# A new order for the stretch between the MLP and the expert blocks

## Chip, cores and metric
One core of one Trainium2 chip. The metric is the device time of one execution of the whole kernel, in microseconds (us), as the median of several runs.

## What is computed
Two layers on x of 2 batches x 512 tokens x 256 features: (1) causal attention with 32 query and 8 key heads and sign-quantised weights; (2) a gated MLP, 256 to 1024 and back, with a Hadamard transform folded into its second weight; (3) a time-mixing block: each token is mixed with its predecessor three times (key, value, receptance), projected, and scanned over time; (4) a mixture of experts: 32 experts of width 96, 4 for each token, and a shared gated expert of width 704. After each part its output is normalised, added to the residual, and normalised again for the next part.

```
# part 3, per feature, over time            # part 4, per token
t = max(u + k_t, w)                         probs = softmax(x @ gate_w); top 4, renormalised
a = exp(-w-t)*a + exp(u+k_t-t)*v_t          out = sum_e c_e * (silu(x@wg_e) * (x@wu_e)) @ wd_e
b = exp(-w-t)*b + exp(u+k_t-t)              shared = (silu(x@sg) * (x@su)) @ sd
wkv = a / b                                 out += sigmoid(x@seg) * shared
z = (wkv * r) @ Wo + bo
```

## The kernel before
Tokens lie as 8 tiles of 128 rows (4 for each batch: `TPB`); products use transposed columns (`cols_hi`, `cols_lo`), each value split in two parts so that three matmul passes give full precision. Everything is unrolled: each of the five engines has its own instruction list, written out by hand, and goes through it strictly in order. Semaphores (`wait_ge`, `then_inc`) join the lists; a wait holds back all that stands behind it on that engine. There is no planner.

The parts are numbered 0 (attention), 1 (MLP), 2 (time mixing), 3 (experts). For each part and batch VectorE (DVE) does `out_stats(part, b)` (statistics of the product in PSUM), POOL a `power` (the inverse root), DVE `out_apply` (scale, add the residual, statistics of the sum), POOL another `power`, and then the rows of the next part are written: `in_apply` (four tiles on DVE), or `in_shift` with `in_half` on DVE and `apply_rows` on ScalarE (ACT). TensorE (PE) transposes the rows.

The MLP is 16 units (u = 0 to 15, 8 for each batch) and the shared expert 12 (units 16 to 27, `shared_up(s)` is unit 16 + s). A unit: PE up product (12 matmuls in two banks of PSUM, banks 0 and 1 for even u, 2 and 3 for odd), ACT silu, DVE gate (`mlp_gate`, hf), ACT high part (h_hi), DVE low part (`hidden_low`, h_lo), PE down product (12 matmuls). PE runs the up of unit u + 1 ahead of the down of unit u. Batch 0's mixing is threaded through units 9 to 15. Then come, for each batch: mixes (ACT `mix`, DVE `mixed`, ACT `m_hi`, POOL `mix_low`), three projections (keys, values, receptances), on ACT exponentials, on DVE `scan`, on ACT `rough_inverse` (log and exp), on DVE `quotient`, the low part `wkv_low`, and on PE `mix_out`. After part 2 follows routing: PE `logits_of`, ACT `copy_logits`, PE `logit_rows`, DVE `route_top`, PE `ranks`, DVE `route_places` (the destination of each token), and POOL `scatter` (16 indirect DMAs for each batch, one for each tile and choice). Batch 1's destinations need batch 0's. SyncE (SP) queues the loads: the chunks of the shared weights, `wgu` half 1 after the last receptances, `wd` after the last `wkv_low`, `wgu` half 0 after the last `mix_out`, and the blocks' rows after all 32 scatters. The blocks of the experts follow, on PE from the end of `shared_down(11)`. POOL also makes the low parts of six weight chunks (`chunk_low`), ahead of the scatters in its list.

In PSUM, batch 1's keys, values and receptances all use banks 6 and 7 one after the other, and batch 0's use 4 and 5; batch 0's `mix_out` uses 4 and 5 as well. A value or receptance product therefore waits until the one before it has been read (`k_read`, `v_read`). For batch 1 ACT reads the keys in `exponents`, after a switch of its function table.

## Times and profile before
| | us |
|---|---|
| median of 3 runs (540.21 to 543.6) | 541.52 |
| the profiled execution | 539.05 |
| its span, first to last instruction | 537.2 |
| PE busy / DVE / ACT / POOL | 439.8 / 336.6 / 279.0 / 237.7 |
| mean granted TensorE clock | 0.917 of full |

Busy times are sums over the span. "remote" as a releaser is an engine's wait whose end the profile can put to no instruction of this core. L lines are the kernel's.

### The profile page before, as it was taken

The numbers are of one execution on the slowest core, as the hardware profiler recorded it, in microseconds if no ns is written. First come the engines' busy times: TensorE is split into PE (matmuls) and PEld (weight loads), VectorE is DVE, ScalarE is ACT, GpSimd is POOL, SyncE is SP. The second block draws the span as 40 slices with busy tenths as digits, with TensorE's granted clock in tenths as the row PEclk, the third lists the DMA queues.
The fourth block names the chain that finished last, engine by engine and source line by source line (L and its number), as shares of the span: only waits on it lengthen the run. The fifth ranks groups of instructions, "written<-read, shape, count | busy, mean of one in ns | idle before, by whom it ended". The sixth has DMA issues, their size and how long they took to land.

```text
span 537.2 us, 10007 instructions
## 1 busy us (share of the span) xinstructions
PE 439.8 (82%) x3396; PEld 300.5 (56%) x3396; DVE 336.6 (63%) x851; ACT 279.0 (52%) x554; POOL 237.7 (44%) x322
## 2 busy tenths in 40 slices
PE   7987999999998799879883376987768999999744
PEld 3764455455454588767653253875656555555343
DVE  5977588787863666465699479835513544554336
ACT  7646677777766625248542865233503445554402
POOL 7874453554853207023023722471560255554600
PEclk9968999999998999979986678897998999999968
DMA  8445253111100594000000019994121344344182
GB/s 225 122 110 158 71 152 117 46 46 28 49 7 2 183 337 124 0 1 1 1 1 29 0 39 271 208 314 127 62 102 42 103 143 124 110 120 120 51 308 88
DMA packets 51674, 55.63 MB, mean 104 GB/s; under 512 B 10080, under 2 KB 42729, under 8 KB 51624
## 3 DMA queue, kind: packets, MB, share of 16 engines
q1 hardware_dynamic: 47176, 46.26, 31.4%
q0 software_dynamic: 4448, 8.73, 4.9%
q8 instruction: 28, 0.46, 0.3%
q14 instruction: 22, 0.18, 0.1%
HBM read 35.22 MB, written 21.73 MB: 106 GB/s over the span
## 4 chain that ended last, share of the span: by engine, by line
PE 49%; DVE 20%; issue 10%; SPq 7%; ACT 6%; DMA 5%; another core or an unknown queue 2%; POOL 1%; POOLq 0%; DVEq 0%; ACTq 0%
PE ps L2474 6%; PE ps L2190 5%; PE ps L2240 5%; PE ps L2455 4%; PE ps L2169 4%; PE ps L2228 4%; PE ps L2230 4%; PE ps L2229 3%; PE ps L2499 3%; PE ps L2148 2%; SPq L564 2%; DVE st L1036 2%; PE ps L2373 2%; DMA max_parts_scratch<-m_cols 2%
## 5 line engine op out<-in xcount | busy, mean ns | idle before, releaser
L1769 ACT ACTIVATE probs<-ps 128x512 f32<-128x512 f32 x160 | 87.0, 597 | 34.9 <-PE ps L2169 33.6
L1137 DVE TENSOR_REDUCE negm<-ps 128x2 f32<-128x1024 f32 (+1 forms) x64 | 67.4, 1080 | 14.2 <-PE ps L2158 13.9
L901 POOL DMA_INDIRECT y_slots_scratch<-yblk,ids x48 | 47.3, 986 | 62.4 <-ACT yblk L1992 25.6
L2190 PE MATMUL ps<-probs,v_all 128*32 128x128 f32 (+3 forms) x512 | 48.4, 453 | 2.0 <-DVE att L1165 1.5
L2148 PE MATMUL ps<-k_all,q_ring 64*128 64x512 f32 (+3 forms) x256 | 46.7, 376 | 2.9 <-DMA q_ring<-q_ring 1.4
L712 POOL TENSOR_TENSOR rstd<-ve,halfneg 128x4 f32<-128x4 f32 x15 | 15.8, 1054 | 74.9 <-DVE ve L1052 20.7
L2169 PE MATMUL ps<-q_ring,k_all 64*128 64x512 f32 (+3 forms) x256 | 40.2, 370 | 10.0 <-ACT probs L1769 6.3
L1805 ACT CAST h_hi<-hf 128x512 fp32r<-128x512 f32 x28 | 17.4, 620 | 58.9 <-DVE hf L1195 51.6
L1532 DVE COPY xcol<-ps 128x256 f32<-128x256 f32 x48 | 20.2, 422 | 42.7 <-PE ps L2455 38.4
L1195 DVE TENSOR_TENSOR hf<-sg,ps 128x512 f32<-128x512 f32 x28 | 19.2, 686 | 43.4 <-remote 17.1
L2169 PEld LDWEIGHTS ps<-q_ring,k_all 64*128 64x128 f32 x256 | 20.7, 186 | 43.4 <-ACT probs L1769 33.9
L869 POOL DMA_INDIRECT x_sorted_scratch<-rows,dest x32 | 32.3, 1010 | 23.8 <-DVE dest L1453 14.5
L2474 PE MATMUL ps<-wgu,xcol 128*64 x188 | 40.6, 339 | 0.0
L762 POOL TENSOR_SCALAR_AFFINE_SELECT probs<-probs 128x512 f32<-128x512 f32 x64 | 40.0, 638 | 0.0
L1140 DVE TENSOR_REDUCE negm<-ps 128x4 f32<-128x1024 f32 (+1 forms) x32 | 30.4, 959 | 14.5 <-PE ps L2158 14.5
L1799 ACT ACTIVATE sg<-ps 128x512 f32<-128x512 f32 x28 | 16.7, 595 | 35.0 <-PE ps L2230 35.0
L2148 PEld LDWEIGHTS ps<-k_all,q_ring 64*128 64x128 f32 x256 | 25.3, 194 | 8.4 <-issue 4.4
L2154 PE MATMUL ps<-hide_cols,identb 64*128 64x128 bf16 x128 | 29.9, 234 | 0.0
L2154 PE MATMUL ps<-hide_swap,swapped 64*128 64x128 bf16 x128 | 29.9, 234 | 0.0
L1984 ACT ACTIVATE gb<-ps 128x96 f32<-128x96 f32 x48 | 12.1, 253 | 33.4 <-PE ps L2476 20.8
L1204 DVE TENSOR_TENSOR h_lo<-hf,h_hi 128x512 fp32r<-128x512 f32 x28 | 20.5, 732 | 13.7 <-ACT h_hi L1805 10.3
L2499 PE MATMUL ps<-wd,hcol 96*64 x94 | 28.2, 381 | 0.0
(367 smaller groups left out, 1364.6 us busy)
## 6 DMA issues: line engine op xcount, KB each, us to landing
x_sorted_scratch<-pad SPq DMA_DIRECT2D x6, 1072.0 KB, 12.3
xblk<-x_sorted_scratch SPq DMA_DIRECT2D x96, 67.0 KB
wgu<-in_moe_w SPq DMA_DIRECT2D x4, 1536.0 KB
ycomb<-y_slots_scratch SPq DMA_DIRECT2D x8, 512.0 KB, 6.9
q_ring<-q_parts_scratch SPq DMA_DIRECT2D x60, 64.0 KB
wd<-in_moe_w SPq DMA_DIRECT2D x1, 3072.0 KB
sraw<-in_moe_w SPq DMA_DIRECT2D x6, 384.0 KB, 3.2
q_parts_scratch<-qparts SPq DMA_DIRECT2D x4, 512.0 KB, 5.4
```

Source lines behind the costliest of these rows:

```text
L762: pool.affine_select(out=tiles, in_=tiles, compare_op=ALU.is_ge, fill=0.0, base=0, pattern=[[0, GQ], [1, P]], channel_multiplier=-1).then_ ...
L869: pool.indirect_dma_start(out=x_sorted, out_offset=bass.IndirectOffsetOnAxis(ap=dest[:, u, j:j + 1], axis=0), in_=rows[:, u, :], in_offset ...
L901: pool.indirect_dma_start(out=y_slots, out_offset=bass.IndirectOffsetOnAxis(ap=ids[:, i:i + 1], axis=0), in_=yblk[:, i % YR, :], in_offset ...
L1137: dve.tensor_reduce(negm[:, par, :, hp, qt], pair_of, AX.X, ALU.max, negate=True).then_inc(s1_read, 1)
L1140: dve.tensor_reduce(negm[:, par, :, :, qt], pair_of.rearrange("p a (h t) -> p a h t", h=nh), AX.X, ALU.max, negate=True).then_inc(s1_read, 1)
L1769: act.activation(probs[:, par, u, :], ps[:, col_unit(g, u), :], ACT.Exp)\
L2148: pe.matmul(ps[:, u % 2 * 2 + rg, end - w:end], q_ring[lane(rg, 64), g % QRING, h0 + h, qt * P:(qt + 1) * P], k_all[lane(rg, 64), g * T:g ...
L2154: pe.matmul(ps[:, u % 2 * 2 + rg, end - P:end], own[lane(rg, 64), :], masks[lane(rg, 64), :], start=False, stop=False)
L2169: mm = pe.matmul(ps[:, col_unit(g, 2 * p + rg), c:c + w], k_all[lane(rg, 64), g * T + kt * P:g * T + (kt + 1) * P], q_ring[lane(rg, 64), g ...
L2190: mm = pe.matmul(ps[32 * h:32 * h + 32, 7, kt * P:T], v_all[:, (g * TPB + kt) * 32:(g * TPB + kt + 1) * 32], probs[:, g % 2, un, c:c + T - ...
L2474: pe.matmul(up[half(0)], cols[:, half(0)], free, start=k == 0, stop=k == DC - 1)
L2499: pe.matmul(ps[half(0), 4 + i % 2, 0:D], hcol[0:F, i % 2, half(0)], free, start=True, stop=True)
```

## The change
It moves work on all five engines between unit 7 of the MLP and unit 23, without altering what is computed. Batch 0's statistics and rows come one and two units later. `z_bank` gives batch 0's `mix_out` banks 0 and 1, and `value_bank` batch 1's values banks 2 and 3; the waits follow. `quotient` loses its first step to `residual`. Batch 1's `mix_low` goes from POOL to DVE. `in_half` takes a part. On ACT `mixes` is cut into `mix_parts` (the products) and `mix_highs` (the silu and high parts), `exponents` into `read_keys` (the two Relu of each half) and `exponents(m)`; the bodies stay. All three engines take batch 1's quotients after several units and batch 0's routing. The diff, without those cuts and with indentation shortened:

```diff
@@ -459,6 +459,14 @@
     return 4 + (2 * CU * g + u) % 3
+def mix_low(eng, b, q):
+    for k in range(DC):
+        eng.wait_ge(mix_hi, (3 * b + q) * DC + k + 1)
+        eng.tensor_tensor(m_lo[:, q, k, :], mixed[:, (3 * b + q) % 2, k, :],
+                          m_hi[:, q, k, :].bitcast(F32), ALU.subtract)\
+            .then_inc(mix_lo, 1)
 def wkv_low(eng, b, m):
     eng.wait_ge(wkv_hi, 2 * b + m + 1)
@@ -485,12 +493,18 @@
 NORMS = [(0, 0), (0, 1), (1, 0), (1, 1), (2, 0), (2, 1), (3, 0), (3, 1)]
+SHIFTS = [(1, 1), (2, 0), (2, 1)]
 POWERS = [(0, 0, 0), (0, 0, 1), (0, 1, 0), (0, 1, 1), (1, 0, 0), (1, 0, 1), (1, 1, 0),
           (1, 1, 1), (2, 0, 0), (2, 0, 1), (2, 1, 0), (2, 1, 1), (3, 0, 0), (3, 1, 0)]
 def z_bank(part, b):
-    return 2 if part == 0 and b == 0 else 4 if part == 3 else 4 + 2 * b
+    if b == 0 and part % 2 == 0:
+        return 2 - part
+    return 4 if part == 3 else 4 + 2 * b
+def value_bank(b):
+    return 2 if b == 1 else 4
 def z_tile(part, b, t):
@@ -874,26 +880,24 @@
     power(6)
     power(7)
     for q in range(3):
-        mix_low(0, q)
+        mix_low(pool, 0, q)
     wkv_low(pool, 0, 0)
+    power(8)
     wkv_low(pool, 0, 1)
-    power(8)
     power(9)
+    pool.wait_ge(rows_ready, 4 * TPB)
+    chunk_low(0)
+    chunk_low(1)
     power(10)
-    chunk_low(0)
     power(11)
-    mix_low(1, 0)
-    mix_low(1, 1)
-    mix_low(1, 2)
-    chunk_low(1)
-    chunk_low(2)
-    for c in range(3, SHARED):
+    for c in range(2, SHARED):
         chunk_low(c)
     pool.wait_ge(s_sorted, 6 * 16)
+    scatter(0)
     power(12)
-    scatter(0)
+    scatter(1)
     power(13)
-    for u in range(1, TILES):
+    for u in range(2, TILES):
         scatter(u)
     for i in range(BLOCKS):
         pool.wait_ge(ids_ready, i + 1)
@@ -1090,11 +1094,12 @@
         dve.scalar_tensor_tensor(nmr[:, h], mv[:, h, 0], -1.0, rstd[:, h],
                                  ALU.mult, ALU.mult).then_inc(nmr_ready, 1)
-    def in_half(b):
-        dve.wait_ge(nmr_ready, b + 1)
+    def in_half(part, b):
+        new = (xb, xa)[part % 2]
+        dve.wait_ge(nmr_ready, SHIFTS.index((part, b)) + 1)
         for t in range(b * TPB, b * TPB + TPB // 2):
-            dve.tensor_scalar(rows[:, t, 0:D], xb[:, t, :], rstd[:, t:t + 1],
+            dve.tensor_scalar(rows[:, t, 0:D], new[:, t, :], rstd[:, t:t + 1],
                               nmr[:, t:t + 1], ALU.mult, ALU.add).then_inc(rows_ready, 1)
     def in_apply(part, b):
@@ -1234,7 +1239,7 @@
         dve.wait_ge(gain_done, 2 * b + m + 1)
         dve.wait_ge(proj_v, 2 * b + m + 1)
-        dve.scalar_tensor_tensor(num[:, m, :], ps[:, 4 + 2 * b + m, :],
+        dve.scalar_tensor_tensor(num[:, m, :], ps[:, value_bank(b) + m, :],
                                  vec[:, BV, m:m + 1], gain[:, m, :], ALU.add,
                                  ALU.mult).then_inc(v_read, 1)
         if b >= 1:
@@ -1245,13 +1250,15 @@
         chain.step(dve.tensor_tensor_scan(num[:, m, :], decay[:, m, :], num[:, m, :],
                                           0.0, ALU.mult, ALU.add))
-    def quotient(b, m):
+    def residual(b, m):
         dve.wait_ge(inv_ready, 2 * b + m + 1)
         chain.settle()
         chain.step(dve.scalar_tensor_tensor(
             decay[:, m, :], den[:, m, :], -1.0, gain[:, m, :], ALU.mult, ALU.mult))
+    def quotient(b, m):
         chain.step(dve.tensor_tensor(num[:, m, :], num[:, m, :], gain[:, m, :],
                                      ALU.mult))
         chain.settle()
@@ -1305,13 +1312,14 @@
             in_apply(0, 1)
         if u == 5:
             split_low(1, 1)
-        if u == HC - 1:
+        if u == HC:
             out_stats(1, 0)
-        if u == HC:
+        if u == HC + 1:
             out_apply(1, 0)
+        if u == HC + 2:
             in_apply(1, 0)
-        if 9 <= u < 12:
-            mixes(0, u - 9)
+        if 11 <= u < 14:
+            mixes(0, u - 11)
         if u == 12:
             first_keys()
@@ -1322,13 +1330,14 @@
     mlp_gate(B * HC - 1)
     scan(0, 1)
     hidden_low(B * HC - 1)
+    residual(0, 0)
     quotient(0, 0)
+    residual(0, 1)
+    out_stats(1, 1)
     quotient(0, 1)
-    out_stats(1, 1)
     out_apply(1, 1)
-    out_stats(2, 0)
-    in_apply(1, 1)
-    out_apply(2, 0)
+    in_shift(1, 1)
+    in_half(1, 1)
     def route_top(b):
@@ -1484,40 +1493,48 @@
         mlp_unit(B * HC + s)
+    out_stats(2, 0)
     mixes(1, 0)
+    mix_low(dve, 1, 0)
+    out_apply(2, 0)
+    mixes(1, 1)
+    mix_low(dve, 1, 1)
     in_shift(2, 0)
-    mixes(1, 1)
+    in_half(2, 0)
     mixes(1, 2)
     scan(1, 0)
+    split_low(3, 0)
     scan(1, 1)
+    route_top(0)
+    shared_gate(0)
+    mix_low(dve, 1, 2)
+    shared_low(0)
+    route_places(0)
+    shared_gate(1)
+    residual(1, 0)
     quotient(1, 0)
-    split_low(3, 0)
     wkv_low(dve, 1, 0)
+    residual(1, 1)
     quotient(1, 1)
-    route_top(0)
     wkv_low(dve, 1, 1)
-    shared_gate(0)
-    route_places(0)
-    shared_low(0)
-    out_stats(2, 1)
-    shared_gate(1)
-    out_apply(2, 1)
     shared_low(1)
     shared_gate(2)
+    shared_low(2)
+    out_stats(2, 1)
+    shared_gate(3)
+    out_apply(2, 1)
+    shared_low(3)
     in_shift(2, 1)
-    in_half(1)
-    shared_low(2)
-    shared_gate(3)
+    in_half(2, 1)
+    shared_gate(4)
+    shared_low(4)
     split_low(3, 1)
-    shared_low(3)
-    route_weights(0)
-    shared_gate(4)
-    route_top(1)
-    shared_low(4)
     shared_gate(5)
     shared_low(5)
+    route_top(1)
+    route_weights(0)
+    shared_gate(6)
     route_places(1)
-    shared_gate(6)
     block_experts()
     shared_low(6)
     route_weights(1)
@@ -1813,12 +1830,21 @@
     def mixes(b, q):
+        mix_parts(b, q)
+        mix_highs(b, q)
+    def mix_parts(b, q):
         act.wait_ge(xt_ready, 2 * b + 2)
-        at = (3 * b + q) % 2
         first = (3 * b + q) * DC
         for k in range(DC):
             need(act, mix_done, first + k - 1)
             act.mul(mix[:, k, :], xT[:, k, 0:T], omt[:, q, k:k + 1]).then_inc(mix_tmp, 1)
+    def mix_highs(b, q):
+        at = (3 * b + q) % 2
+        first = (3 * b + q) * DC
         if b >= 1:
             act.wait_ge([proj_k, proj_v, proj_r][q], DC * b)
         for k in range(DC):
...
@@ -1898,16 +1925,15 @@
         if u == 5:
             split_high(1, 1)
             shift(0, 1)
-        if u == 9:
+        if u == 11:
             columns(0)
             mixes(0, 0)
-        if u == 10:
+        if u == 12:
             mixes(0, 1)
-        if u == 11:
+            first_exponents()
+        if u == 13:
             mixes(0, 2)
             shift(1, 0)
-        if u == 12:
-            first_exponents()
     for u in range(B * HC - 2, B * HC):
         act.wait_ge(mul_done, u - 1)
         silu(u, 2 * (u % 2), u % 2)
@@ -1921,34 +1947,34 @@
         h = slice(b * TPB, (b + 1) * TPB)
         act.wait_ge(route_ex, b + 1)
         act.activation(wtop[:, h, :], wtop[:, h, :], ACT.Exp).then_inc(route_exp, 1)
-    def apply_rows(b, first):
-        act.wait_ge(nmr_ready, b + 1)
+    def apply_rows(part, b, first):
+        new = (xb, xa)[part % 2]
+        act.wait_ge(nmr_ready, SHIFTS.index((part, b)) + 1)
         for t in range(b * TPB + first, (b + 1) * TPB):
-            act.activation(rows[:, t, 0:D], xb[:, t, :], ACT.Identity,
+            act.activation(rows[:, t, 0:D], new[:, t, :], ACT.Identity,
                            bias=nmr[:, t:t + 1], scale=rstd[:, t:t + 1])\
                 .then_inc(rows_ready, 1)
     wkv_high(0, 0)
     wkv_high(0, 1)
     chunk_high(1)
+    apply_rows(1, 1, TPB // 2)
     columns(1)
     mixes(1, 0)
     mixes(1, 1)
-    mixes(1, 2)
+    mix_parts(1, 2)
+    apply_rows(2, 0, TPB // 2)
+    read_keys()
     act.preload_act_table_set(LOG_AND_EXP)
-    exponents()
-    apply_rows(0, 0)
+    exponents(0)
+    split_high(3, 0)
+    exponents(1)
     rough_inverse(1, 0)
-    rough_inverse(1, 1)
     chunk_high(2)
     chunk_high(3)
-    split_high(3, 0)
-    wkv_high(1, 0)
     copy_logits(0)
-    shift(1, 1)
-    chunk_high(4)
-    wkv_high(1, 1)
-    route(0)
+    rough_inverse(1, 1)
     def shared_unit(s):
@@ -1957,17 +1983,24 @@
         silu(u, 2 * (u % 2), u % 2)
         high(u, u % 2)
+    mix_highs(1, 2)
     shared_unit(0)
+    chunk_high(4)
     chunk_high(5)
     shared_unit(1)
+    wkv_high(1, 0)
+    shift(1, 1)
+    wkv_high(1, 1)
+    shared_unit(2)
     shift(2, 0)
-    shared_unit(2)
-    apply_rows(1, TPB // 2)
     shared_unit(3)
+    apply_rows(2, 1, TPB // 2)
+    shared_unit(4)
     split_high(3, 1)
-    shared_unit(4)
+    shared_unit(5)
     copy_logits(1)
-    shared_unit(5)
+    act.preload_act_table_set(LOG_AND_EXP)
+    route(0)
     route(1)
     shared_rows(0)
     shared_unit(6)
@@ -2348,25 +2381,28 @@
     def values(b):
+        if b == 0:
+            pe.wait_ge(k_read, 4)
+        project(b, 1, 1, value_bank(b), proj_v)
+    def receptances(b):
+        pe.wait_ge(v_read, 2)
         pe.wait_ge(k_read, 4 * b + 4)
-        project(b, 1, 1, 4 + 2 * b, proj_v)
-    def receptances(b):
-        pe.wait_ge(v_read, 2 * b + 2)
         project(b, 2, 2, 4 + 2 * b, proj_r)
     def mix_out(b):
         pe.wait_ge(s_tail, 48)
         for pair in range(2):
-            pe.wait_ge(wkv_done, DC * b + pair + 1)
+            if b == 1:
+                pe.wait_ge(wkv_done, DC + pair + 1)
             pe.matmul(ps[:, z_bank(2, b) + pair, :].rearrange("p (t d) -> p t d", d=D),
                       ones[0:1, :], bo_sb[0:1, :].unsqueeze(1).to_broadcast((1, 2, D)),
                       start=True, stop=False, skip_group_check=True)
         for k, t in [(0, 0), (0, 1), (0, 2), (0, 3), (1, 0), (1, 1), (1, 2), (1, 3)]:
-            if k == 0 and t % 2 == 0:
-                pe.wait_ge(wkv_lo, DC * b + t // 2 + 1)
+            if t == 0:
+                pe.wait_ge(wkv_lo, DC * b + k + 1)
             ts = slice(b * T + t * P, b * T + (t + 1) * P)
             pairs = ((cols_hi, rwhi), (cols_lo, rwhi), (cols_hi, rwlo))
             for n, (c, w) in enumerate(pairs):
@@ -2419,6 +2455,8 @@
         cs = slice(b * T, (b + 1) * T)
         if b == 0:
             pe.wait_ge(m_lo_ready, c + 1)
+        if s == 1:
+            pe.wait_ge(v_read, 4)
         for w in range(2):
             pe.wait_ge(silu_done if w == 0 else mul_done, u - 1)
             for k in range(DC):
@@ -2512,7 +2550,7 @@
             pe.wait_ge(cols_l, DC * TURNS[1, 1] + DC)
         if u < B * HC - 1:
             mlp_up(u)
-        if u == 10:
+        if u == 11:
             pe.wait_ge(rows_ready, 3 * TPB)
             transposes(2, 0, rows_tile(0))
         mlp_down(u - 1)
@@ -2532,31 +2570,31 @@
     transposes(2, 1, rows_tile(1))
     keys(1)
     values(1)
-    receptances(1)
     pe.wait_ge(rows_ready, 5 * TPB)
     transposes(3, 0, rows_tile(0))
     logits_of(0)
+    shared_up(0)
     logit_rows(0)
-    shared_up(0)
+    shared_up(1)
     ranks(0)
+    shared_up(2)
+    receptances(1)
+    shared_down(0)
+    shared_up(3)
+    shared_down(1)
     mix_out(1)
-    shared_up(1)
-    shared_down(0)
-    shared_up(2)
-    shared_down(1)
-    shared_up(3)
+    shared_up(4)
     shared_down(2)
+    shared_up(5)
+    shared_down(3)
+    shared_down(4)
     pe.wait_ge(rows_ready, 6 * TPB)
     transposes(3, 1, rows_tile(1))
-    shared_up(4)
+    shared_down(5)
     logits_of(1)
-    shared_down(3)
+    shared_up(6)
     logit_rows(1)
-    shared_up(5)
     ranks(1)
-    shared_down(4)
-    shared_down(5)
-    shared_up(6)
     block_row()
     for s in range(7, 2 * SHARED):
         shared_up(s)
```

## Rows read from the trace of the kernel before

**Rows 1.** the engines by stage: stretch, busy time (instructions), clock, DMA
```profile
226.00:265.50 39.50, 34.07 (x169) 28.33 (x170) 22.74 (x53) 23.68 (x39) 8.73 (x8) 0.91 0.00 1
265.50:290.30 24.80, 15.95 (x72) 12.11 (x71) 22.91 (x55) 7.62 (x11) 7.65 (x6) 0.82 0.00 0
290.30:326.70 36.40, 18.95 (x64) 13.82 (x65) 25.54 (x39) 26.26 (x43) 15.56 (x10) 0.70 0.17 52
326.70:340.60 13.90, 11.05 (x48) 7.69 (x47) 12.75 (x35) 5.34 (x9) 3.67 (x2) 0.75 1.19 268
340.60:379.70 39.10, 31.45 (x179) 25.71 (x177) 23.47 (x77) 15.26 (x27) 18.33 (x18) 0.91 0.78 196
379.70:414.10 34.40, 24.95 (x135) 21.35 (x136) 9.94 (x25) 8.22 (x15) 16.06 (x16) 0.90 0.25 81
```

**Rows 2.** TensorE in time, 222 to 290: start, duration, line, tiles, [idle before <-releaser]
```profile
222.72 0.40 PE L2228 MATMUL ps<-cols_hi,w1hi 128*128 128x512 f32 x1
...
227.11 0.36 PE L2240 MATMUL ps<-w2hi,h_hi 128*128 128x256 f32 x1 [1.47 <-DVE h_lo L1204]
...
228.62 0.40 PE L2228 MATMUL ps<-cols_hi,w1hi 128*128 128x512 f32 x1
...
234.49 1.97 PE L2202 MATMUL ps<-ident,rows 128*128 128x128 f32 x8 [2.96 <-DVE rows L1109]
```

**Rows 3.** VectorE in time, 263 to 292
```profile
263.22 0.69 DVE L1195 TENSOR_TENSOR hf<-sg,ps 128x512 f32<-128x512 f32 x1 [0.65 <-issue]
...
268.02 0.75 DVE L1237 SCALAR_TENSOR_TENSOR num<-ps,vec,gain 128x512 f32<-128x512 f32 x1
...
271.51 0.69 DVE L1253 SCALAR_TENSOR_TENSOR decay<-den,gain 128x512 f32<-128x512 f32 x1
...
277.88 1.41 DVE L1036 BATCH_NORM_STATS2 st<-ps 128x6 f32<-128x256 f32 x4
...
281.11 0.16 DVE L1070 SCALAR_TENSOR_TENSOR nmrz<-mv,rstd 128x4 f32<-128x4 f32 x1 [1.12 <-POOL rstd L712]
...
284.73 0.17 DVE L1083 TENSOR_SCALAR ve<-mv 128x4 f32<-128x4 f32 x1
...
287.38 2.91 DVE L1109 TENSOR_SCALAR rows<-xa,rstd,nmr 128x256 f32<-128x256 f32 x4
```

**Rows 4.** TensorE in time, 280 to 300
```profile
290.34 1.97 PE L2202 MATMUL ps<-ident,rows 128*128 128x128 f32 x8 [5.14 <-DVE rows L1109]
```

**Rows 5.** TensorE in time, 300 to 345
```profile
308.87 0.80 PE L2228 MATMUL ps<-m_hi,rwhi 128*128 128x512 f32 x1 [6.07 <-ACT gain L1854]
```

**Rows 6.** VectorE in time, 311 to 345
```profile
326.65 0.29 DVE L1337 COPY logits<-ps 128x136 f32<-128x136 f32 x1
...
334.73 1.69 DVE L1410 SCALAR_TENSOR_TENSOR ex<-in,nb 128x32 f32<-128x32 f32 x1
...
339.17 0.17 DVE L1453 CAST dest<-destf 128x16 uint32<-128x16 f32 x1
...
340.64 1.43 DVE L1036 BATCH_NORM_STATS2 st<-ps 128x6 f32<-128x256 f32 x4 [0.71 <-PE ps L2373]
```

**Rows 7.** ScalarE in time, 370 to 382
```profile
375.79 1.57 ACT L1890 ACTIVATE xa<-ps,wsum 128x256 f32<-128x256 f32 x4 [0.97 <-PE ps L2240]
377.38 1.28 ACT L1799 ACT_TABLE_LOAD   x1
```

**Rows 8.** VectorE in time, 356 to 369
```profile
361.97 0.69 DVE L1195 TENSOR_TENSOR hf<-sg,ps 128x512 f32<-128x512 f32 x1 [3.96 <-remote]
367.75 0.30 DVE L1337 COPY logits<-ps 128x136 f32<-128x136 f32 x1 [5.09 <-remote]
```

**Rows 9.** VectorE in time, 386 to 404
```profile
391.76 0.69 DVE L1195 TENSOR_TENSOR hf<-sg,ps 128x512 f32<-128x512 f32 x1 [4.57 <-remote]
...
402.43 0.69 DVE L1195 TENSOR_TENSOR hf<-sg,ps 128x512 f32<-128x512 f32 x1 [8.60 <-remote]
```

**Rows 10.** POOL's groups of instructions, 340.6 to 379.7
```profile
L869 POOL DMA_INDIRECT x_sorted_scratch<-rows,dest x16 | 16.3, 1017 | 4.6 <-issue 4.6
```

More of the change, by code:

```diff
@@ L848, in _ @@
             pool.memset(onesE[:, :], 1.0).then_inc(s_const2, 1)
-            def mix_low(b, q):
-                for k in range(DC):
-                    pool.wait_ge(mix_hi, (3 * b + q) * DC + k + 1)
-                    pool.tensor_tensor(m_lo[:, q, k, :], mixed[:, (3 * b + q) % 2, k, :],
-                                       m_hi[:, q, k, :].bitcast(F32), ALU.subtract)\
-                        .then_inc(mix_lo, 1)
             def chunk_low(c):
@@ L1830, in mixes, with read_keys @@
                     act.copy(m_hi[:, q, k, :], mixed[:, at, k, :]).then_inc(mix_hi, 1)
+            def read_keys():
+                for m in range(DC):
+                    act.wait_ge(proj_k, 2 + m + 1)
+                    act.wait_ge(wkv_done, m + 1)
+                    act.activation(decay[:, m, :], ps[:, 6 + m, :], ACT.Relu,
+                                   bias=ubw[:, m:m + 1]).then_inc(k_read, 1)
+                    act.activation(gain[:, m, :], ps[:, 6 + m, :], ACT.Relu,
+                                   bias=wub[:, m:m + 1], scale=-1.0).then_inc(k_read, 1)
             def copy_logits(b):
```

20 lines of the change are left out of this document (6 added, 14 removed).

## The prediction

> **What bounds the kernel now.** I read the table of busy time by stage first, since the shares over the whole span say nothing about this stretch. From 226 to 414 us no engine is full: TensorE is busy 34.1 of 39.5 us in the MLP, then 16.0 of 24.8, 19.0 of 36.4, 11.1 of 13.9, 31.5 of 39.1 and 25.0 of 34.4, and its granted clock falls to 0.70 in the third stage [rows 1]. The reader should see an alternation: a chain runs from engine to engine, VectorE (DVE) most of all (22.9 of 24.8 us in the second stage). So I followed five events through the timelines: batch 1's transposed rows at 290.34, its values product at 308.87, batch 0's logits on DVE at 326.65, the end of `mix_out(1)` at 340.6 (DVE's next statistics start at 340.64), and batch 1's destinations, ready at 379.7 [rows 1, 4, 5, 6]. From that last event to the first expert block at 414.1 it is 34.4 us with 16 scatters and the last shared units in it [rows 1]. After 414.1 nothing changes. What the change is worth is how much earlier it has the destinations of batch 1, plus what the waits of the last 34.4 us do.
>
> **Prices used.** A unit on TensorE, up and down: 228.62 - 222.72 = 5.90, less the 1.47 of idle in it, 4.4 us [rows 2]. A unit's chain on the other engines, up to its low part: about 2.6 (four operations of 0.6 to 0.7). `out_stats` to the next start 277.88 to 280, 2.1; `out_apply` with its statistics 281.11 to 284.90, 3.8; POOL's power 1.1; one scan of a half 3.2 and gate and low part with it 4.2 (263.22 to 271.51 is two); one `quotient` with `residual` 2.8 [rows 3]. Eight transposes at the low clock 1.97 [rows 4].
>
> **Step 1, the MLP's end (to 265).** Before, statistics, scaling and rows of batch 0 stand behind units 7 and 8 and make TensorE wait 1.47 and 2.96 us [rows 2]. Spread over units 8, 9 and 10, each exceeds by little the 4.4 us of a unit: the first wait goes, at `out_apply` about 0.4 is left, at the transposes (now behind the up product of unit 11) about 2. TensorE is then some 5.5 us ahead. ScalarE is not: its list has columns, three mixes, the exponentials with two table switches, and the shift, all in units 11 to 13, so silu(14) is reached at about 259.0. Gate(14) comes at 259.6 against 263.22 [rows 3]: 3.6 ahead.
>
> **Step 2, to the rows of batch 1.** From gate(14) to the first quotient nothing changes in kind (8.3 us, to 268.0). Then 2.8 for `residual` and `quotient` of the first half, 0.7, a wait of about 1 for the last down product, 2.1, 2.1, 3.8, 1.1 of power and 1.2 for two tiles of rows beside two on ScalarE: 282.8. Before it is 290.34 [rows 4]; `out_stats(2, 0)` and two tiles have left the queue, and `chunk_low` no longer runs beside the rows, which took 2.91 for four tiles [rows 3] against 1.4 for the same four in batch 0. Lead 7.5.
>
> **Step 3, keys and values of batch 1.** Transposes (low clock), columns, mixes, and DVE's own two `mix_low` (0.7 each against 1.3 on POOL): keys at 289.3. `out_apply(2, 0)` now stands in DVE's list, 3.8, then two mixes and two low parts: values at 296.0. They don't wait for ScalarE's reading of the keys any more (6.07 of idle [rows 5]). Lead 12.9, the largest. On DVE the added low parts cost 6 x 0.7 = 4.2 us, beside other engines' waits except for those counted here.
>
> **Step 4, scans and batch 0's routing.** ScalarE has `apply_rows`, four Relu and the first exponentials by 301.4; scan, `split_low(3, 0)` and scan make DVE busy to 308.7; TensorE has the logits at 306.5 to 308.4, and puts `shared_up(0)` ahead of the 34-row transposes: 309.8 at full clock, 313 at half. So the logits reach DVE at 310 to 313 against 326.65 [rows 6]: lead 14 to 17. Routing to destinations (3.6 for the mask, then gate(0), two low parts, the unit's low part and 4.8 for the places) gives 321 to 326 against 339.3.
>
> **Step 5, where the lead goes.** Batch 1's quotients now stand behind all that. Gate(1), two times 2.8, two `wkv_low` with ScalarE's high part before each (1.3 each, and 1.7 of `shift(1, 1)` beside), low(1): 9.6. Then TensorE's down(1) and `mix_out(1)`, 24 matmuls and the bias, 5.6. The end of `mix_out(1)` is at 336.3 (full clock, no collision) to 341. A collision is `chunk_low` beside the places: one such POOL operation stretches a DVE operation on 32 elements to 1.69 us [rows 6], where its neighbours take 0.2. The middle is 338.6 against 340.6: the lead is 2.0 of once 15.
>
> **Step 6, from there to batch 1's destinations.** Before: 39.1 us [rows 1], which hold waits put down to "remote": DVE's gate 3.96 late, the logits 5.09, of which some 1.7 after their transposes were done and the rest because ScalarE's copy came late too [rows 8]; 7.1 in all on the chain, so 32.0 without them. After, counted from the end of `mix_out(1)`: statistics and gate(3) 2.8; power, apply, low(3) to 7.7; power behind `scatter(1)` to 9.4; rows to 10.7; unit 4 to 13.3, and TensorE's down(4) now stands ahead of the transposes; these to 15.8; split to 17.1, unit 5 and its low part to 20 or 21; down(5), logits, up(6), row transposes to 25.5 or 27; `route_top(1)` 3.6; `route_weights(0)` 0.7; then ScalarE's `shared_rows(0)` 1.57 and table load 1.28 [rows 7], silu, gate(6), 3.6 together, all of which DVE's list has ahead of `route_places(1)`, 5.8 before and after: 39.9. The new order costs 7.9 on its own in this stage: down(4), down(5), up(6) and gate(6) are put in front. Against 39.1, +0.8 if no "remote" wait comes. They came while indirect DMAs and weight loads ran (DMA share 0.78 [rows 1]), both run in this stage again, and one of about 4 us with half a chance of falling on the chain is +2.0.
>
> **Steps 7 and 8.** Block experts no longer stand behind gate(6): -0.5. The 16 scatters of batch 1 (1.3 apart: 16.3 busy and 4.6 between [rows 10]) and the units after are the same; two waits of 4.57 and 8.60 us [rows 9] I take as before. The three weight loads start 3 us earlier to 1 later; their cover up to 414 is the 34.4 us of the last stage. Batch 0's scatters (20.9 us with gaps) are cut by a POOL power that waits for `out_stats(2, 1)`, but are done some 20 us ahead of batch 1's: nothing.
>
> **Sum.** -2.0 + 0.8 + 2.0 - 0.5 = +0.3, on the profiled execution's 539.05: 539.35. That execution is 2.47 below the median of the runs; on the median it is 541.8.
>
> Of the table switch the rows show 1.28 us and the next operation straight behind. The Trainium skill, ScalarE: Activation LUTs, "What ACT_TABLE_LOAD costs", gives 2.66 us for a switch, the load and a drain; an estimate by it adds 1.4 for the one on the chain of step 6, 543.2. I keep the row.
>
> **Rivals.** *A, the forecast* (0.42): the lead is used up by the end of `mix_out(1)` and step 6; by its terms 536 to 547. *B, faster* (0.32): the clock stays high from 300 on (end of `mix_out(1)` 4.3 earlier), no "remote" wait before the destinations (+0.8 only), and one of the two late ones gone, 4.4: -4.3 + 0.8 - 0.5 - 4.4 = -8.4, 533.1. For it: the 6.07 and 5.14 of idle that it needs gone do go [rows 4, 5]; and the waits are tied to no product, so that other instructions may meet them. Against: four waits in 45 us. The Trainium skill, Runtime: NRT & Kernel Launch, "Instruction fetch mechanics", holds that fetching instructions is mostly hidden; if these waits are fetches, by that rule they would be absent as in B, but the trace has four waits of 4 to 9 us that nothing here releases. *C, slower* (0.26): DVE and ScalarE are one serial chain in step 6, with gate(6) ahead of `route_places(1)`, so every foreign wait counts in full. With the end of `mix_out(1)` at 341 (+0.4), 2.2 more for down(4) and transposes at the low clock after 4 us of idle, and the same 7.1 as before: 0.4 + 0.8 + 2.2 + 7.1 - 0.5 = +10.0, 551.5; it decides from one full wait of 4 us on that chain together with the low clock, +7, 548.5. That the change doesn't do what it says (a second table load kept at the repeated preload, 1.28 on the scans) is inside A.
>
> **Numbers.** Something over 1% is 5.4 us, about what a measurement here can tell: faster is below 536.1, slower above 546.9. Chances as above: faster 0.32, same 0.42, slower 0.26. The range leaves out the lower third of B and the upper third of C: 532.5 to 549.5.
>
> **What would show it.** Transposes of batch 1 at 282 to 284, values at 295 to 298 with no long idle, logits on DVE at 310 to 314, `dest` for batch 0 at 321 to 326; steps 1 to 4 are wrong if these miss by over 3 us. Step 5: statistics of part 2, batch 1, at 336 to 341. Step 6: gate(6) waits 3 us or more for silu behind a table load; from `mix_out(1)` to the destinations 40 to 44 us. If that distance is 35 or less, or the destinations come before 374, the forecast fails on the fast side; if DVE has over 10 us of "remote" waits before them, on the slow side.

## The result, and the profile after

The changed kernel takes 548.47 us (median of 10 runs, 545.93 to 553.33) against 540.39 us for the kernel before on the same chip (10 runs, 535.93 to 543.6). The ratio is 1.0158, 95% interval 1.0114 to 1.0203: slower by 8.5 us. The profiled execution takes 548.04 us, its span is 545.9 (before 537.2), its mean granted clock 0.910 (before 0.917).

The table by stage, with the columns of [rows 1], cut where the same events now lie: 2.4 us behind gate(14), the transposes of batch 1, batch 0's logits on DVE, the start of `down(1)`, the end of `mix_out(1)`, batch 1's destinations, the first expert block.

```profile
226.00:258.90 32.90, 29.63 (x161) 24.94 (x159) 20.36 (x43) 22.52 (x37) 8.65 (x7) 1.00 0.00 1
258.90:280.30 21.40, 14.00 (x65) 11.08 (x65) 17.95 (x44) 8.10 (x12) 4.93 (x4) 0.76 0.00 0
280.30:310.10 29.80, 17.17 (x63) 12.38 (x63) 22.51 (x43) 21.59 (x34) 10.96 (x6) 0.71 0.18 52
310.10:332.40 22.30, 13.45 (x70) 10.44 (x69) 20.27 (x48) 8.82 (x16) 8.20 (x6) 0.98 0.57 150
332.40:344.40 12.00, 12.00 (x41) 9.23 (x42) 1.21 (x2) 2.71 (x6) 0.00 (x0) 0.50 1.15 218
344.40:387.30 42.90, 21.86 (x119) 17.73 (x117) 21.84 (x74) 13.07 (x24) 13.98 (x14) 0.78 0.54 134
387.30:422.80 35.50, 28.61 (x134) 22.65 (x135) 9.36 (x25) 5.99 (x10) 16.20 (x16) 0.83 0.24 78
```

The fifth row is the one to see: 12.0 us in which TensorE is busy throughout at a granted clock of 0.50 (1.2 GHz of 2.4), and DVE for 1.21. Everything on the chain goes through TensorE there, at half speed. The kernel before has 8.2 us of that kind for its `mix_out(1)`, mostly at the low level too:

```profile
332.39:340.60 8.21, 8.21 (x32) 5.67 (x30) 7.20 (x16) 1.35 (x2) 1.80 (x1) 0.58 1.18 249
```

The 12.0 us vary. Three kernels of the experiments (1, 3 and 8) have the same lists up to this point and the same 4.93 us of idle ahead of it; in them the stage takes 11.0 us at a granted 0.57, because the clock is back after 9.4 to 9.6 us, where here it stays low to the end.

Where the time lies can be read against one early event that the change does not touch, TensorE's transposes of batch 1's rows for the MLP (209.23 before, 207.22 after; from one execution to another they move by some us, since the attention ahead of them does). Times from there, in us:

| | before | after | difference |
|---|---|---|---|
| transposes of batch 1 in part 2 | 81.1 | 73.1 | -8.0 |
| batch 0's logits on DVE | 117.4 | 102.9 | -14.5 |
| `dest` of batch 0 | 130.1 | 115.7 | -14.4 |
| end of `mix_out(1)` | 131.4 | 137.2 | +5.8 |
| `dest` of batch 1 | 170.5 | 180.1 | +9.6 |
| first expert block | 204.8 | 215.6 | +10.8 |

So a lead of 14.4 us turns into a lag of 5.8 between batch 0's destinations and the end of `mix_out(1)`, and 3.8 and 1.1 are added in the last two stages. (The spans differ by 8.7 and not by 10.8, since the attention ended 2.0 earlier in this execution.)

TensorE after, the answers to [rows 4, 5] and then to the end of `mix_out(1)`; columns: start, duration, engine, line, operation, count, idle before and its releaser.

```profile
280.30 1.97 PE L2235 MATMUL ps<-ident,rows 128*128 128x128 f32 x8 [1.67 <-ACT rows L1956]
286.62 0.77 PE L2261 MATMUL ps<-m_hi,rwhi 128*128 128x512 f32 x1 [4.36 <-DVE m_lo L466]
292.94 0.50 PE L2261 MATMUL ps<-m_hi,rwhi 128*128 128x512 f32 x1 [1.53 <-DVE m_lo L466]
...
323.00 0.38 PE L2273 MATMUL ps<-schunk,h_hi 128*128 128x256 f32 x1 [3.01 <-DVE dest L1462]
...
327.05 0.39 PE L2263 MATMUL ps<-cols_lo,schunks 128*128 128x512 f32 x1
332.37 0.58 PE L2273 MATMUL ps<-schunks,h_hi 128*128 128x256 f32 x1 [4.93 <-DVE h_lo L1209]
...
335.23 3.78 PE L2400 MATMUL ps<-bo_sb,ones 1*128 1x512 f32 x4
338.94 0.58 PE L2409 MATMUL ps<-rwhi,cols_hi 128*128 128x256 f32 x1
...
344.01 0.41 PE L2409 MATMUL ps<-rwlo,cols_hi 128*128 128x256 f32 x1
```

The 6.07 and 5.14 of idle are 1.53 and 1.67. Then two new ones: 3.01 for `dest` (`shared_down(0)` waits for it by its semaphore), and 4.93 for the low part of unit 1, which DVE makes after routing and both quotients. After these 4.93 us the twelve matmuls of `down(1)` take 2.86 us (332.37 to 335.23), the bias products 3.71, and 24 matmuls 5.48 (338.94 to about 344.42): 12.05 in all.

DVE after, from the last low part to batch 1's destinations, and ScalarE beside it (answers to [rows 6 to 8]):

```profile
333.60 0.69 DVE L1209 TENSOR_TENSOR h_lo<-hf,h_hi 128x512 fp32r<-128x512 f32 x1 [0.68 <-ACT h_hi L1822]
344.46 1.43 DVE L1040 BATCH_NORM_STATS2 st<-ps 128x6 f32<-128x256 f32 x4 [10.18 <-PE ps L2409]
...
373.08 0.30 DVE L1346 COPY logits<-ps 128x136 f32<-128x136 f32 x1 [7.87 <-PE ps L2428]
...
380.94 0.69 DVE L1200 TENSOR_TENSOR hf<-sg,ps 128x512 f32<-128x512 f32 x1 [3.60 <-ACT sg L1816]
...
387.14 0.17 DVE L1462 CAST dest<-destf 128x16 uint32<-128x16 f32 x1
```

```profile
377.44 1.57 ACT L1917 ACTIVATE xa<-ps,wsum 128x256 f32<-128x256 f32 x4 [2.35 <-DVE wtop L1383]
379.02 1.28 ACT L1816 ACT_TABLE_LOAD   x1
380.31 0.60 ACT L1816 ACTIVATE sg<-ps 128x512 f32<-128x512 f32 x1
```

10.18 us of DVE's time pass behind the slow `mix_out(1)`. Gate(6), ahead of `route_places(1)`, waits 3.60 for a silu behind `shared_rows(0)` and a table load.

### The profile page after: what moved, and what is told of

The parts are those of the page before. It is cut to its first block, busy times and chain, and to the rows that moved or that the text cites. A ratio compares the mean times of both kernels' runs of the same rounds, so it can differ in the third digit from the quotient of the medians.

```text
span 545.9 us, 10004 instructions
## 1 busy us (share of the span) xinstructions
PE 442.1 (81%) x3396; PEld 301.7 (55%) x3396; DVE 335.0 (61%) x857; ACT 277.4 (51%) x553; POOL 230.1 (42%) x316
## 4 chain that ended last, share of the span: by engine, by line
PE 45%; DVE 17%; issue 14%; ACT 8%; SPq 7%; DMA 4%; POOL 3%; another core or an unknown queue 1%; POOLq 0%; DVEq 0%; ACTq 0%
PE ps L2512 6%; PE ps L2273 5%; PE ps L2223 5%; PE ps L2202 4%; PE ps L2493 4%; PE ps L2261 4%; PE ps L2262 3%; PE ps L2263 3%; PE ps L2537 3%; PE ps L2181 2%; SPq L578 2%; DMA max_parts_scratch<-m_cols 2%; PE ps L2235 2%; POOL x_sorted_scratch L875 2%; SPq L606 2%
## 5 line engine op out<-in xcount | busy, mean ns | idle before, releaser
L1145 DVE TENSOR_REDUCE negm<-ps 128x4 f32<-128x1024 f32 (+1 forms) x32 | 30.4, 958 | 14.4 <-PE ps L2191 14.4
L2273 PE MATMUL ps<-schunks,h_hi 128*128 128x256 f32 x80 | 20.6, 338 | 16.6 <-DVE h_lo L1209 13.2
```

The costliest lines, as they stand in the source:

```text
L2273: mm = pe.matmul(z_tile(part, b, t), h[:, par, ts], w, start=start and n == 0 and t % 2 == 0, stop=False, skip_group_check=True)
```

## The experiments

Each timed run is set against the kernel before on its own chip. "From the transposes" means from the event used in the table above.

### 1. Gate(6) behind the destinations

```diff
             route_weights(0)
-            shared_gate(6)
             route_places(1)
+            shared_gate(6)
```

> The changed kernel with one swap on DVE: gate(6) behind route_places(1) instead of ahead of it. Theory O (the order of the queues is the price): gate(6) waited for silu behind shared_rows(0) and a table load until 380.94, while the ranks were ready at 377.96; the destinations of batch 1 come 3.0 to 3.6 us earlier than 387.3, and the whole is about 3 us faster than the changed kernel (545.5). Rival W (low clock and waits that no instruction releases set the end, the order does not): under 1 us.

Measured: ratio 1.0087 (1.0043 to 1.0131); in brackets, here and below, the 95% interval. `route_places(1)` no longer waits for the silu; `dest` comes 176.6 us from the transposes against 180.1, the first block 211.6 against 215.6. The interval overlaps the changed kernel's, so the ratio alone doesn't part them; the trace shows the 3.6 us of wait gone and 3.5 gained. That term of step 6 is real and of the size forecast, as far as one trace of each kernel tells.

### 2. Batch 1's quotients and `mix_out(1)` ahead again

On DVE `residual`, `quotient` and `wkv_low` of batch 1 go ahead of `route_places(0)` and gate(1); on ScalarE the high parts and `shift(1, 1)` ahead of the last two chunks and unit 1; on TensorE:

```diff
             receptances(1)
+            mix_out(1)
             shared_down(0)
             shared_up(3)
             shared_down(1)
-            mix_out(1)
```

> The changed kernel with batch 1's quotients, its two wkv_low and mix_out(1) ahead of batch 0's route_places and of down(0), up(3), down(1). Theory O: the quotients start at about 316 instead of 323.5, the end of mix_out(1) moves from 344.4 to 329 to 333, batch 0's destinations go from 322.9 to about 330, and the destinations of batch 1 come 8 to 11 us earlier; 538 to 540. Rival W: TensorE is at the low clock after its wait whatever stands there, and the gain is 3 us or less (545 or more).

Measured: ratio 0.9999 (0.995 to 1.0048). The slowdown is gone, but the kernel is no faster than the one before. TensorE in this kernel:

```profile
323.56 1.12 PE L2400 MATMUL ps<-bo_sb,ones 1*128 1x512 f32 x2
327.27 1.36 PE L2400 MATMUL ps<-bo_sb,ones 1*128 1x512 f32 x2 [2.59 <-DVE den L1269]
328.56 0.58 PE L2409 MATMUL ps<-rwhi,cols_hi 128*128 128x256 f32 x1
...
331.29 0.35 PE L2409 MATMUL ps<-rwhi,cols_hi 128*128 128x256 f32 x1
331.48 0.27 PE L2409 MATMUL ps<-rwhi,cols_lo 128*128 128x256 f32 x1
```

`mix_out(1)` ends at 332.95, 121.3 from the transposes: 15.9 earlier than in the changed kernel and 10.1 earlier than before. DVE then has to do `route_places(0)` first, so the statistics start at 339.83, 128.2 from the transposes: 9 earlier than after. The first block is 8.3 earlier. So of the lead of 14.4 us at batch 0's destinations 3.2 are left at the statistics (131.4 before): the order alone does not keep it. The step that loses the lead is the one that the forecast calls step 5.

### 3. The end of the routing nearer to its old order

Experiment 1's edit, and `route_top(1)` ahead of low(5) on DVE, `copy_logits(1)` ahead of unit 5 on ScalarE, and on TensorE:

```diff
             shared_down(3)
-            shared_down(4)
             pe.wait_ge(rows_ready, 6 * TPB)
             transposes(3, 1, rows_tile(1))
-            shared_down(5)
+            shared_down(4)
             logits_of(1)
-            shared_up(6)
             logit_rows(1)
+            shared_down(5)
+            shared_up(6)
             ranks(1)
```

> The changed kernel with another order from mix_out(1) on: transposes of batch 1 ahead of down(4), logits and their rows ahead of down(5) and up(6), the copy of the logits ahead of unit 5 on ScalarE, and gate(6) behind route_places(1). Theory O: of the 42.8 us between mix_out(1) and the destinations of batch 1, 6 to 9 go; 540 to 543. Rival W: the waits that nothing releases take their place, 3 us or less (545 or more).

Measured: ratio 1.0031 (0.999 to 1.0071). The logits reach DVE 155.5 us from the transposes instead of 165.9, 10.4 earlier; the destinations only 7.1 earlier. (1.4 us of either were there at the end of `mix_out(1)`, which the edit does not touch: the clock came back sooner in this execution.) The rest went into a wait that was not there before, for the ranks, which still stand behind `down(5)` and `up(6)`, as they did not in the kernel before:

```profile
363.39 0.30 DVE L1346 COPY logits<-ps 128x136 f32<-128x136 f32 x1 [1.05 <-remote]
375.13 0.66 DVE L1401 TENSOR_TENSOR over<-ps,thr 128x480 f32<-128x480 f32 x1 [6.89 <-PE ps L2447]
```

`down(5)` in turn waits 6.08 us for the low part that DVE makes behind `route_top(1)`.

### 4. Both orders together

Experiments 2 and 3 in one kernel.

> Both orders together: quotients and mix_out(1) ahead of batch 0's places, and the other order after mix_out(1). Theory O: the gains add up, 15 to 19 us below the changed kernel, 530 to 533, and so faster than the kernel before by 1.5 to 2%. Rival W: they do not add up, and it stays at or above the kernel before (540).

Measured: ratio 0.9898 (0.9851 to 0.9945), faster than the kernel before. Against the changed kernel that is -0.026; the two edits alone gave -0.0159 and -0.0127, together -0.0286: they add up nearly. In time that is 14 us, a little under the 15 to 19 expected. The wait for the ranks is there again, 7.08 us.

### 5. The end of the MLP alone

The kernel before, with the statistics, scaling and rows of batch 0 over units 8, 9 and 10, and ScalarE's columns, mixes and exponentials in units 11 to 13, and nothing else of the change:

```diff
-                if u == HC - 1:
+                if u == HC:
                     out_stats(1, 0)
-                if u == HC:
+                if u == HC + 1:
                     out_apply(1, 0)
+                if u == HC + 2:
                     in_apply(1, 0)
```

> The kernel before with only the MLP part of the change: batch 0's statistics, scaling and rows in units 8, 9 and 10, transposes, columns, mixes and first exponentials one to two units later. Theory O: gate(14) comes 4 to 5 us earlier after batch 0's other transposes and nothing behind it is reordered, so most of that stays: 3 to 5 us faster than before (ratio 0.991 to 0.995). Rival L (slack further on absorbs any lead of this size, as the changed kernel lost its own): within 1 us.

Measured: ratio 0.9909 (0.9873 to 0.9944), 537.72 us against 542.6. Its one profile (543.5 us) lies well above its median, so its late part is not read; in the early part the first scan comes 4.8 us and the transposes of batch 1 5.3 us nearer to the reference event than before, which is what the runs gained. So part of the change pays by itself; the rest, as ordered, cost over twice as much.

### 6. The ranks ahead of `down(5)`

Experiment 4's kernel with one line moved:

```diff
             logit_rows(1)
-            shared_down(5)
             shared_up(6)
             ranks(1)
+            shared_down(5)
             block_row()
```

> e5 with ranks(1) on TensorE right behind up(6), ahead of down(5). In e5 the mask was ready at 363.8 and the ranks ran at 371.3, behind down(5) and up(6), while DVE waited 7.08 us. Theory O: 6 to 7 us faster than e5, ratio to the kernel before 0.977 to 0.980. Rival W: under 2 us, since the time until the scatters end and the first block is then set by something else.

Measured: ratio 0.9809 (0.9738 to 0.988). The interval just overlaps experiment 4's. The step is 0.0089, 4.8 us, where 6 to 7 were expected; in the traces the destinations come 160.8 us from the transposes against 166.1, 5.3 earlier. DVE waits 0.57 for the ranks instead of 7.08:

```profile
362.80 0.66 DVE L1401 TENSOR_TENSOR over<-ps,thr 128x480 f32<-128x480 f32 x1 [0.57 <-PE ps L2447]
368.40 0.17 DVE L1462 CAST dest<-destf 128x16 uint32<-128x16 f32 x1
```

### 7. Statistics and rows of batch 1 one unit earlier

On top of experiment 6, for DVE (ScalarE, TensorE and POOL's powers likewise):

```diff
             route_places(0)
+            out_stats(2, 1)
             shared_gate(1)
             shared_low(1)
+            out_apply(2, 1)
             shared_gate(2)
             shared_low(2)
-            out_stats(2, 1)
-            shared_gate(3)
-            out_apply(2, 1)
-            shared_low(3)
             in_shift(2, 1)
             in_half(2, 1)
+            shared_gate(3)
+            shared_low(3)
```

> e6 with both POOL powers of part 2, batch 1, ahead of scatter(0) and scatter(1), and its statistics, scaling, rows and transposes on all engines about one unit earlier. Theory O: out_stats(2, 1) starts 4 us earlier and the waits for a power (0.5 and 1.9) go: 3 to 6 us faster than e6, ratio 0.968 to 0.973. Rival W: nothing, the chain is limited by the alternation of ScalarE and DVE: within 1.5 us of e6.

Measured: ratio 0.9826 (0.9744 to 0.9909), no different from experiment 6. The third transposes come 135.3 us from the reference event instead of 141.0, but the destinations 161.7 instead of 160.8: the 5.7 us are lost before the mask, where DVE stands for 8.43 us ahead of gate(5). It waits for a silu on ScalarE, and in ScalarE's list `copy_logits(1)` stands ahead of that silu. The last product of the logits starts at 351.91, but the copy starts at 359.69:

```profile
351.91 0.39 PE L2263 MATMUL ps<-cols_lo,gate_hi 128*34 128x512 f32 x1
359.69 0.58 ACT L1872 COPY logits_t<-ps 34x512 f32<-34x512 f32 x1 [8.11 <-remote]
360.79 0.69 DVE L1200 TENSOR_TENSOR hf<-sg,ps 128x512 f32<-128x512 f32 x1 [8.43 <-issue]
```

Experiment 6 has the same wait at the same copy, 5.19 us. So the lead goes into a longer wait that no instruction releases; batch 0's last scatter is issued at 357.97, 1.7 us before it ends. What it waits for stays open.

### 8. The scatters of batch 1 held back

The changed kernel, its batch 1 scatters not started until all shared products are done. It parts the scatters from the units that run beside them.

```diff
             for u in range(2, TILES):
+                if u == TPB:
+                    pool.wait_ge(down_done, B * (HC + SHARED))
                 scatter(u)
```

> The changed kernel with batch 1's 16 scatters held on POOL until the last shared down product. It is to show where the waits of the last 35.5 us before the first block come from. Rival W1 (the indirect DMAs cause them): with none running, the last shared unit ends 23 to 26 us after the destinations of batch 1 instead of 35, no wait of over 2 us is put down to remote there; the scatters and loads then take 28 us more, so the whole is 14 to 18 us slower, about 563. Rival W2 (they are tied to the place in the instruction lists, whatever the DMA engines do): the units still take 33 us or more, and the whole is 570 or above.

Measured: 571.11 us, a single execution. The same shared units, with scatters beside them (the changed kernel, DVE in the first fence, ScalarE in the second) and without (this kernel: units, then the scatters and the rows' load):

```profile
400.81 0.69 DVE L1200 TENSOR_TENSOR hf<-sg,ps 128x512 f32<-128x512 f32 x1 [4.69 <-remote]
```

```profile
398.64 0.60 ACT L1816 ACTIVATE sg<-ps 128x512 f32<-128x512 f32 x1 [3.25 <-remote]
409.97 0.60 ACT L1816 ACTIVATE sg<-ps 128x512 f32<-128x512 f32 x1 [7.82 <-remote]
```

```profile
389.70:417.20 27.50, 25.28 (x134) 21.45 (x134) 9.45 (x24) 6.10 (x10) 0.00 (x0) 0.89 0.00 1
417.20:442.10 24.90, 0.00 (x0) 0.02 (x1) 0.00 (x0) 2.26 (x6) 15.39 (x16) 0.54 0.28 96
```

Without scatters the units take 27.5 us instead of 35.5 (23 to 26 were expected), and neither DVE nor ScalarE has a "remote" wait in them. The waits go when the indirect DMAs go, and cost 8 us. But held back the scatters and the load of the blocks' rows take 24.9 us by themselves, more than is won. The total came out above the 563 that the first theory gave, and not because of this tail, which was priced at 28. The first block comes 16.4 us later from the transposes than in the changed kernel, as that theory had it (14 to 18); the rest of the 23.2 by which the span is longer lies outside: 2.9 ahead of the reference event and 3.9 behind the first block (127.0 us against 123.1).

### 9. The idle time ahead of `mix_out(1)` filled

The changed kernel; TensorE repeats products of unit 3, whose values stay the same, in the 4.93 us in which it stood idle.

```diff
-                    for k in range(DC):
+                    for again in range(2 + w if s == 3 else 1):
+                        for k in range(DC):
```

> The changed kernel, in which TensorE repeats up products of unit 3 of the shared expert (gate bank once more, up bank twice more: 18 matmuls, 0.23 us each at full clock, 4.1 us) in the 4.93 us in which it otherwise stands idle ahead of down(1) and mix_out(1). The result of the unit is the same. Theory T (the idle stretch costs the clock, and the clock is what made down(1) and mix_out(1) take 12.05 us): with 0.8 us of idle left, down(1), bias and mix_out take 6.4 (down 1.4, two bias pairs of 1.12, 24 matmuls of 0.118 = 2.8), so mix_out(1) ends about 5.5 us earlier against the rows of batch 1, ratio to the kernel before about 1.0158 - 0.010 = 1.006. Rival M (the matmuls are slow there because of the DMA traffic, share 1.15, or of the f32 bias, whatever ran before): the three still take 11 to 12 us at a granted clock of 0.50 and the ratio stays at 1.014 to 1.017. Rival L (the clock stays high but later steps take it back, since DVE's gates and POOL's chunks stand behind the same units): mix_out(1) earlier by 5, destinations by under 2, ratio 1.012 or more.

Measured: ratio 1.006 (1.0024 to 1.0096), its interval clear of the changed kernel's 1.0114 to 1.0203. TensorE did 18 matmuls more and the kernel is 1% faster, 5 us. Its stages (up(3) with the repeats; `down(1)` and `mix_out(1)`; to the destinations; to the first block) and its instructions:

```profile
322.80:331.00 8.20, 8.20 (x31) 6.65 (x31) 6.68 (x10) 3.35 (x7) 3.41 (x4) 0.82 1.18 313
331.00:338.80 7.80, 7.80 (x42) 6.39 (x41) 0.69 (x1) 2.71 (x6) 0.00 (x0) 0.82 1.13 215
338.80:381.70 42.90, 21.83 (x118) 17.79 (x117) 21.83 (x74) 13.07 (x24) 14.01 (x14) 0.78 0.62 150
381.70:417.20 35.50, 27.49 (x135) 22.77 (x136) 9.36 (x25) 5.99 (x10) 16.13 (x16) 0.83 0.23 78
```

```profile
330.78 0.40 PE L2263 MATMUL ps<-cols_lo,schunks 128*128 128x512 f32 x1
331.01 0.29 PE L2273 MATMUL ps<-schunks,h_hi 128*128 128x256 f32 x1
...
332.56 1.98 PE L2400 MATMUL ps<-bo_sb,ones 1*128 1x512 f32 x4
334.46 0.39 PE L2409 MATMUL ps<-rwhi,cols_hi 128*128 128x256 f32 x1
...
335.87 0.33 PE L2409 MATMUL ps<-rwlo,cols_hi 128*128 128x256 f32 x1
336.00 0.41 PE L2409 MATMUL ps<-rwhi,cols_hi 128*128 128x256 f32 x1
```

`down(1)` now takes 1.55 us (2.86), the bias 1.90 (3.71), and the 24 matmuls 4.3 (5.48), the second half of them again at the low level: 7.75 for 12.05, at a DMA share of 1.13 against 1.15. So it is not the traffic. (The 0.82 of the first row is a low spell from 322.1 to 325.4, well ahead of these products.) Cut where the level changes:

```profile
331.00:336.00 5.00, 5.00 (x29) 3.59 (x28) 0.69 (x1) 2.71 (x6) 0.00 (x0) 1.00 1.11 218
336.00:338.80 2.80, 2.80 (x15) 2.80 (x14) 0.00 (x0) 0.00 (x0) 0.00 (x0) 0.50 1.15 210
```

The two later stages are the same to 0.1 us as in the changed kernel, so all of it reaches the first block (211.0 against 215.6 from the reference event, 4.6 less). Set against the 11.0 us of the three other executions, the gain in this stage is 3.2 us instead of 4.3; the ratios, of 12 and 10 runs, give 5 us with about 3 to either side. This experiment shows the cause and about its size: half clock, after idle, on the only engine that the chain goes through.

### 10. The same idea in the best version

Experiment 6's kernel; the first bias product of `mix_out(1)` four times, in the 2.59 us of waiting for the second quotient.

```diff
-                    pe.matmul(ps[:, z_bank(2, b) + pair, :]...
+                    for again in range(4 if b == 1 and pair == 0 else 1):
+                        pe.matmul(ps[:, z_bank(2, b) + pair, :]...
```

> The best version so far (both orders undone, ranks ahead of down(5)), in which TensorE issues the first bias product of mix_out(1) four times instead of once, in the 2.59 us in which it waits for the second quotient; the value in the bank is the same. Theory T (idle costs the clock): the second bias pair and the 24 matmuls, 5.5 us in that version (first 4 us of them at half clock), take about 4.0; mix_out(1) ends 1.3 to 1.8 earlier against the rows of batch 1, ratio 0.978 (0.9809 less 0.003). Rival M (traffic, or something else that idle has no part in): same 5.5 us, plus 0.2 for what the repeats overrun, ratio 0.981. As the second timing of the same order it also shows whether 2% in front of the kernel before holds on another chip: expected below 0.985 by either.

Measured: ratio 0.9773 (0.9718 to 0.9829), the value expected, but not for the reason given. Stages of this kernel (the bias products; the 24 matmuls; to the destinations; to the first block):

```profile
324.90:329.70 4.80, 4.79 (x12) 1.73 (x11) 3.80 (x6) 2.94 (x7) 0.00 (x0) 0.99 0.79 210
329.70:334.30 4.60, 4.56 (x25) 4.36 (x24) 4.43 (x8) 1.47 (x3) 3.61 (x2) 0.64 1.22 290
334.30:370.20 35.90, 25.23 (x154) 21.40 (x154) 25.70 (x84) 14.37 (x27) 18.02 (x18) 0.95 1.03 260
370.20:404.60 34.40, 26.87 (x134) 21.43 (x135) 9.96 (x26) 8.21 (x15) 15.80 (x16) 0.90 0.24 80
```

From the first bias product to the end of `mix_out(1)` it is 9.36 us, and 9.37 in experiment 6. TensorE was busy for all of 4.8 us with products of one row of weights, at a granted 0.99, and the matmuls behind them fell to 0.64 all the same. The theory as I had put it (an idle TensorE loses the clock, a busy one keeps it) fails here: not every busy work keeps it. In experiment 9 too the level falls at 336.0 behind 1.9 us of such products. What the profile has better is the way to the destinations, 35.9 against 39.4: in experiment 6's profile `copy_logits(1)` has a "remote" wait of 5.19 us, here there is none. The two intervals overlap, so no difference between the versions is shown. Both beat the kernel before, by about 2%, on two chips.

## Why the prediction was right and wrong

It said 541.8 us, no change likeliest, range 532.5 to 549.5. The time is in the range, 6.7 us above the value. By the forecast's own limits (slower above 546.9) it is the case to which it gave the least, 0.26; the range held it because it was wide enough for that case.

**Steps 1 to 4: right.** Gate(14) at 256.4 (forecast 259.6), the transposes at 280.3 (forecast 282.8), the values at 292.9 (296.0), the logits on DVE at 310.1 (310 to 313), `dest` of batch 0 at 322.9 (321 to 326). This execution runs 2.0 us early, and with that taken off they miss by 1.2 at most. The second table load at the repeated preload did stay, 1.28 us at 296.69.

**Step 5: right in kind, wrong in one size, and that is three quarters of the error.** From `dest` to `down(1)` the forecast had 9.6, and it is 9.4. For `down(1)` with `mix_out(1)` it had 5.6, a full clock's price; they took 12.05. The remaining 1.4 is `dest` at the late end of its span. That makes 7.8 us. From the reference event the first block comes 10.8 us later than before, where the forecast had 0.3; step 6 adds 1.0 and the last stage 1.6 to the 7.8. The span of the step, 336.3 to 341, holds no us for the half clock: its upper end is `dest` at 326 with 9.6 and 5.6 behind it. Rival C adds 0.4 there, though the kernel before has 8.2 us for the same `mix_out(1)` at a granted 0.58, and [rows 1] gives 0.75 around it. Nor is 5.6 quite the full clock's price: by the rows of experiment 9 `down(1)` takes 1.55 and the bias 1.90, and 24 matmuls at 0.12 make 2.9, together 6.3. So of the 6.4 us that are missing 0.7 are the sum's, 4.7 the low clock's as three other executions show it (11.0), and 1.1 what it took beyond that in this one. The forecast's own times also hold the idle time that goes before it: TensorE has only `down(0)` and one up product, 4.4 us together, in the 9.6 us of DVE and ScalarE. Experiment 9 takes the clock back for 4.3 of the 6.4 us without touching the order. Experiment 2, which moves the products ahead, has the end of `mix_out(1)` 15.9 us earlier and the statistics behind it 9.

**Step 6: right in its total, in part by luck.** 42.9 us from `mix_out(1)` to the destinations; forecast 41.9, 40 to 44 as the sign. But 2.0 of the 41.9 were an allowance for a "remote" wait, and none fell on this chain. In its place came the low clock, which the step had left out and rival C had priced at 2.2. Gate(6) waits 3.60 for the silu behind the table load, as put; from the logits to `dest` 14.2 against 13.7. (`shared_rows(0)`, the load, silu and gate(6) are put at 3.6 together, while 1.57, 1.28, 0.6 and 0.7 make 4.1, which is what they took.) The logits were 1.7 later than the upper bound: batch 1's transposes take 1.91 us where they take 1.04 at full clock, and `down(5)` and the first of `logits_of(1)` run at half clock behind 3.37 us of idle (0.76 between 358 and 366). The new order's price was put at 7.9. Experiment 3 undoes part of it, since `down(4)`, `down(5)` and `up(6)` still stand ahead of the ranks, and has the destinations 7.1 earlier and the first block 8.0, 1.4 of them from the clock; with the ranks moved as well (experiment 6) DVE takes 32.5 us from the start of these statistics to the destinations instead of 42.9. So 7.9 was rather too little.

**Steps 7 and 8: 1.6 short.** The last stage takes 35.5, not 34.4 less 0.5. It takes 34.4 to 35.7 in every kernel of this study that doesn't hold the scatters, whatever stands in it, so the 0.5 had no ground: the last long wait ends about when the scatters do (409.97 and 408.8 here).

**The rivals.** C, slower, named the sign and even a figure (548.5), but from other terms: it wanted a "remote" wait of 4 us ahead of the destinations, which did not come, and 2.2 for the low clock in step 6, which did come. Its argument that nothing covers the chain was right. B's ground (high clock from 300 on) is what failed: 0.66 from 300 to 310 and 0.50 from 332 to 344, with 0.98 between; nor was one of the two late waits gone (4.69 and 7.82).

**The table load and the unexplained waits.** The table load ends at 380.30 and the silu starts at 380.31, so the row's 1.28 stands. The 2.66 us that the Trainium skill, ScalarE: Activation LUTs, "What ACT_TABLE_LOAD costs", gives for a switch isn't seen here. Of the waits, experiment 8 shows that they go when the indirect DMAs are held back. The Trainium skill, Runtime: NRT & Kernel Launch, "Instruction fetch mechanics", calls the cost of a fetch mostly hidden. The profile lists two DMA queues of the kind "instruction" (28 and 22 packets in the changed kernel); not one of these packets falls between 402 and 411, where ScalarE waits 7.82 us, nor between 394 and 403 in the kernel before, where DVE waits 8.60. That speaks against fetches as the cause, but doesn't rule them out.
